# Causal linear attention in a Macaron block: score products of which every second has half its columns, exchanged token halves, and reordered first loads

## What was changed

Inside an odd chunk of 128 tokens the two halves of 64 tokens change places on the partitions; for this every transfer of x or of the output is split in three, one for the even chunks and two for the halves of the odd ones. A key half that lies later in its chunk has no earlier query to serve, so from the second pair of a sequence on its product takes only the 64 queries of its own half. The part of the scores that is then not written holds old, non-negative values of the first pair. The mask therefore becomes a minimum with 0 or the largest float32, with a second pattern for odd chunks that GpSimd builds at the start. The first loads of x go out on both queues, ahead of the weights, and each of the three weights has a semaphore of its own.

```diff
+        def token_parts(dram, sbuf, first, last):
+            d, s = dram.rearrange("(c p) d -> p c d", p=P), sbuf
+            even, odd = slice(first, last, 2), slice(first + 1, last, 2)
+            return [(d[:, even, :], s[:, even, :]),
+                    (d[0:HEAD, odd, :], s[HEAD:P, odd, :]),
+                    (d[HEAD:P, odd, :], s[0:HEAD, odd, :])]
...
+        X0_PARTS = [part for g in range(2) for part in token_parts(x[0], x_in, g * NH, (g + 1) * NH)]
         def _(sp):
             sp.dma_start(ffn_w_sb[:], ffn_w).then_inc(ffn_w_loaded, 16)
-            sp.dma_start(w_raw[:, 2, :], Wv).then_inc(w_loaded, 16)
+            for dram, sbuf in X0_PARTS[3:]:
+                sp.dma_start(sbuf, dram).then_inc(x0_loaded, 16)
+            sp.dma_start(w_raw[:, 2, :], Wv).then_inc(w_loaded[0], 16)
+            sp.dma_start(w_raw[:, 1, :], Wk).then_inc(w_loaded[1], 16)
+            sp.dma_start(w_raw[:, 0, :], Wq).then_inc(w_loaded[2], 16)
             for i, v in enumerate((ln1_g, ln1_b, ln2_g, ln2_b)):
                 sp.dma_start(gb[:, i:i + 1], v.rearrange("(d o) -> d o", o=1)).then_inc(gb_loaded, 16)
-            sp.dma_start(w_raw[:, 1, :], Wk).then_inc(w_loaded, 16)
-            sp.dma_start(w_raw[:, 0, :], Wq).then_inc(w_loaded, 16)
...
             for g in range(2):
                 sp.wait_ge(tail_out_set, g + 1)
-                sp.dma_start(out[B - 1].rearrange("(c p) d -> p c d", p=P)[:, g * NH:(g + 1) * NH, :],
-                             x2[:, HALF[g]].rearrange("p (c d) -> p c d", c=NH)).then_inc(x3_stored, 16)
+                for dram, sbuf in token_parts(out[B - 1], x2[:].rearrange("p (c d) -> p c d", c=NC),
+                                              g * NH, (g + 1) * NH):
+                    sp.dma_start(dram, sbuf).then_inc(x3_stored, 16)
...
-            pool.memset(causal[:], 1.0).then_inc(fills, 1)
+            pool.memset(causal[:, 0, :], LARGEST).then_inc(fills, 1)
...
+            pool.memset(causal[0:HEAD, 1, HEAD:P], 0.0).then_inc(consts, 1)
...
+            pool.memset(causal[HEAD:P, 1, 0:HEAD], LARGEST).then_inc(consts, 1)
...
+            pool.tensor_copy(causal[0:HEAD, 1, 0:HEAD], causal[0:HEAD, 0, 0:HEAD]).then_inc(consts, 1)
...
+            pool.tensor_copy(causal[HEAD:P, 1, HEAD:P], causal[HEAD:P, 0, HEAD:P]).then_inc(consts, 1)
...
                 for c in range(NC):
-                    t = slice(c * P, (c + 1) * P)
-                    for h in range(2):
+                    for h in ((0, 1), (1, 0))[c % 2]:
+                        t = queries_after(b, p, c, h)
                         s, to = slice(c * P + h * HEAD, c * P + (h + 1) * HEAD), slice(h * HEAD, (h + 1) * HEAD)
                         for e in range(2):
                             r = slice(e * HEAD, (e + 1) * HEAD)
                             last = pe.matmul(sc[e][to, t], kT[r, p % 2, s], qT[r, p % 2, t], start=True, stop=True)
...
+            def queries_after(b, p, c, h):
+
+                later = h == (c + 1) % 2
+                if p > 0 and later:
+                    return slice(c * P + h * HEAD, c * P + (h + 1) * HEAD)
+                return slice(c * P, (c + 1) * P)
...
-                act.dma_start(x_in[:], x[a].rearrange("(c p) d -> p c d", p=P)).then_inc(x_loaded, 16)
+                for dram, sbuf in token_parts(x[a], x_in, 0, NC):
+                    act.dma_start(sbuf, dram).then_inc(x_loaded, 16)
...
                 m = (2, 1, 0)[i]
-                act.wait_ge(w_loaded, 16 * 3)
+                act.wait_ge(w_loaded[i], 16)
...
-                    dve.tensor_tensor(probs[:, e, :, :], sc[e][:].rearrange("p (n t) -> p n t", t=P),
-                                      causal[:].unsqueeze(1).to_broadcast([P, NC, P]), ALU.mult).then_inc(masked, 1)
+                    dve.tensor_tensor(probs[:, e, :, :].rearrange("p (m n) t -> p m n t", n=2),
+                                      sc[e][:].rearrange("p (m n t) -> p m n t", n=2, t=P),
+                                      causal[:].unsqueeze(1).to_broadcast([P, NC // 2, 2, P]),
+                                      ALU.min).then_inc(masked, 1)
...
+            dve.wait_ge(consts, 6)
             dve.wait_ge(ffn_w_loaded, 16)
```

More of the change, by code:

```diff
@@ L31 @@
 AUG = HEAD + 2
+LARGEST = float(np.finfo(np.float32).max)
 FRONT_AND_BACK = ["wo", "ffn1_T", "ffn1", "mlp_T", "gelu0", "gelu1", "gelu2", "gelu3", "wf2",
@@ L83, in sem @@
             return ctx.enter_context(nc.semaphore(name))
+        def token_parts(dram, sbuf, first, last):
[4 more added lines that the diff above has]
+                    (d[HEAD:P, odd, :], s[0:HEAD, odd, :])]
         ident = sb("ident", [P, P])
-        causal = sb("causal", [P, P])
+        causal = sb("causal", [P, 2, P])
         neg_half = sb("neg_half", [P, NC])
@@ L160, in macaron_kernel @@
         kv = ks[:, 0:(NC - 1) * AUG].rearrange("p (c n) -> p c n", c=NC - 1)
-        w_loaded = sem("w_loaded")
+        w_loaded = [sem(f"w_loaded{i}") for i in range(3)]
         back_w_loaded = sem("back_w_loaded")
@@ L235, in store @@
                 sp.wait_ge(mx_drained, turn.mx("ffn2"))
-                sp.dma_start(out[turn.back].rearrange("(c p) d -> p c d", p=P),
-                             x2[:].rearrange("p (c d) -> p c d", c=NC)).then_inc(x3_stored, 16)
+                for dram, sbuf in token_parts(out[turn.back], x2[:].rearrange("p (c d) -> p c d", c=NC), 0, NC):
+                    sp.dma_start(dram, sbuf).then_inc(x3_stored, 16)
             store(turn_at(1))
@@ L244, in _ @@
                 sp.wait_ge(tail_out_set, g + 1)
-                sp.dma_start(out[B - 1].rearrange("(c p) d -> p c d", p=P)[:, g * NH:(g + 1) * NH, :],
-                             x2[:, HALF[g]].rearrange("p (c d) -> p c d", c=NH)).then_inc(x3_stored, 16)
-            sp.wait_ge(x3_stored, 16 * (B + 1))
+                for dram, sbuf in token_parts(out[B - 1], x2[:].rearrange("p (c d) -> p c d", c=NC),
+                                              g * NH, (g + 1) * NH):
+                    sp.dma_start(dram, sbuf).then_inc(x3_stored, 16)
+            sp.wait_ge(x3_stored, 16 * 3 * (B + 1))
         @block.gpsimd
@@ L258, in _ @@
                                pattern=[[-1, P]], channel_multiplier=1).then_inc(consts, 1)
-            pool.affine_select(out=causal[:], in_=causal[:], compare_op=ALU.is_ge, fill=0.0, base=0,
+            pool.affine_select(out=causal[:, 0, :], in_=causal[:, 0, :], compare_op=ALU.is_ge, fill=0.0, base=0,
                                pattern=[[1, P]], channel_multiplier=-1).then_inc(consts, 1)
+            pool.wait_ge(consts, 2)
+            pool.memset(causal[0:HEAD, 1, HEAD:P], 0.0).then_inc(consts, 1)
+            pool.wait_ge(consts, 3)
+            pool.memset(causal[HEAD:P, 1, 0:HEAD], LARGEST).then_inc(consts, 1)
+            pool.wait_ge(consts, 4)
+            pool.tensor_copy(causal[0:HEAD, 1, 0:HEAD], causal[0:HEAD, 0, 0:HEAD]).then_inc(consts, 1)
+            pool.wait_ge(consts, 5)
+            pool.tensor_copy(causal[HEAD:P, 1, HEAD:P], causal[HEAD:P, 0, HEAD:P]).then_inc(consts, 1)
+            pool.wait_ge(consts, 6)
             pool.memset(neg_half[:], -0.5).then_inc(fills, 1)
@@ L287, in residual_sum @@
                 if not (isinstance(c, int) and c == 0):
-                    pool.wait_ge(x3_stored, c * 16)
+                    pool.wait_ge(x3_stored, c * 48)
                 pool.wait_ge(x1_kept, c + 1)
@@ L333, in _ @@
             inverse_root("ln2", B + 1, chunks(1))
-            pool.wait_ge(x3_stored, (B - 1) * 16)
+            pool.wait_ge(x3_stored, (B - 1) * 48)
             for g in range(2):
@@ L500, in scores @@
                             last = pe.matmul(sc[e][to, t], kT[r, p % 2, s], qT[r, p % 2, t], start=True, stop=True)
-                            if c == NC - 1 and h == 1:
+                            if c == NC - 1 and h == 0:
                                 last.then_inc(scored, 1)
@@ L813, in iteration @@
                         copy_from_mx(turn, "ffn2_T", uT)
[L815 to L818, removed]
+            for dram, sbuf in X0_PARTS[:3]:
+                act.dma_start(sbuf, dram).then_inc(x0_loaded, 16)
             copy_w_hi(0)
@@ L978, in iteration @@
                 if a is not None:
-                    dve.wait_ge(x_loaded, a * 16)
+                    dve.wait_ge(x_loaded, a * 48)
                     statistics("ffn1", a + 2, x_rows)
@@ L1032, in _ @@
             for g in range(2):
-                dve.wait_ge(x0_loaded, 16 * 2)
+                dve.wait_ge(x0_loaded, 16 * 6)
                 statistics("ffn1", g + 1, x_rows, halves[g])
```

## The computation

```python
x = x + 0.5 * (_layernorm(x) @ sign(weight).T)
# attention block, on _layernorm(x); its result is added to x
    h = _layernorm(x, ln1_g, ln1_b)
    Q, K = phi(h @ Wq), phi(h @ Wk)         # phi(x) = elu(x) + 1, so both are positive
    V = h @ Wv
    S, z = cumsum(K outer V), cumsum(K)     # over the tokens: causal
    x = x + ((Q . S) / max(Q . z, 1e-6)) @ Wo
    x = x + gelu(_layernorm(x, ln2_g, ln2_b) @ Wf1) @ Wf2
x = x + 0.5 * (_layernorm(x) @ sign(weight).T)
```

## Baseline

| | |
|---|---|
| time, median of 3 runs | 581.16 us (580.53 to 581.28) |
| time of the profiled execution | 581.1 us |
| its span | 579.4 us |
| TensorE matmuls busy | 544.9 us (94%) |
| VectorE busy | 371.5 us (64%) |
| ScalarE busy | 314.5 us (54%) |
| GpSimd busy | 78.8 us (14%) |
| load of x for one sequence, 256 KB | 2.9 us from issue to landing |
| loads of Wv, Wk, Wq, 512 KB each | 3.9, 5.5 and 6.4 us from issue to landing |

### Its profile

The page is one execution under the profiler, slowest core; times in us unless marked ns, Lnnn a source line. Parts: engine busy times, 40 slices in busy tenths (PEclk is TensorE's granted clock), DMA queues, the critical chain, the costliest instruction groups (busy, mean ns, idle before and its releaser), DMA issues.

```text
span 579.4 us, 19339 instructions
## 1 busy us (share of the span) xinstructions
PE 544.9 (94%) x8557; PEld 466.8 (81%) x8557; DVE 371.5 (64%) x1053; ACT 314.5 (54%) x619; POOL 78.8 (14%) x125
## 2 busy tenths in 40 slices
PE   2799999999999999999999999999999999999976
PEld 1588889887897879878898878978788788988865
DVE  3679755956578654967559574695648773484832
ACT  3565564755547653674726646475544756366322
POOL 2403000300013000310004000030002200010021
PEclk9999999999999999999999999999999999999987
DMA  6000000001000010000100010000100000000000
GB/s 204 18 3 3 6 16 2 3 1 38 3 2 2 2 38 2 3 1 3 38 2 2 1 39 2 3 2 2 38 1 3 2 2 21 2 2 2 21 0 19
DMA packets 11427, 8.12 MB, mean 14 GB/s; under 512 B 976, under 2 KB 10832, under 8 KB 11344
## 3 DMA queue, kind: packets, MB, share of 16 engines
q1 hardware_dynamic: 7104, 4.79, 2.8%
q10 hardware_dynamic: 4240, 2.10, 1.2%
HBM read 4.79 MB, written 2.10 MB: 12 GB/s over the span
## 4 chain that ended last, share of the span: by engine, by line
PE 83%; ACT 7%; DVE 6%; DMA 1%; issue 1%; SPq 1%; POOL 0%; POOLq 0%; DVEq 0%
PE avs L527 11%; PE sc L500 10%; PE pr_k L408 10%; PE mx L377 9%; PE pr_q L408 7%; PE ks L461 5%; PE sc L408 4%; PE mx L399 4%; PE avs L408 4%; PE ks L482 3%; PE avs L517 3%; PE pr_k L468 3%; PE mx L357 3%; PE mx L364 2%; DVE probs L905 2%; PE mx L388 2%
## 5 line engine op out<-in xcount | busy, mean ns | idle before, releaser
L905 DVE TENSOR_TENSOR probs<-sc,causal 128x512 f32<-128x512 f32 x128 | 82.4, 685 | 12.5 <-PE sc L500 11.7
L889 DVE SCALAR_TENSOR_TENSOR kT<-e_k,r_k 128x512 f32<-128x512 f32 x64 | 46.6, 729 | 65.8 <-ACT r_k L726 65.6
L763 ACT ACTIVATE oT<-ks 128x512 f32<-128x512 f32 x63 | 37.8, 600 | 87.4 <-PE ks L461 87.4
L527 PEld LDWEIGHTS avs<-v_aug,probs 128*64 128x64 f32 x2048 | 65.5, 137 | 12.0 <-issue 9.4
L527 PE MATMUL avs<-v_aug,probs 128*64 128x65 f32 x2048 | 74.5, 225 | 0.1
L500 PE MATMUL sc<-qT,kT 64*64 64x128 f32 x2048 | 70.7, 275 | 0.0
L500 PEld LDWEIGHTS sc<-qT,kT 64*64 64x64 f32 x2048 | 55.2, 132 | 13.4 <-issue 10.0
L725 ACT ACTIVATE e_k<-pr_k 128x512 f32<-128x512 f32 x64 | 38.3, 598 | 33.1 <-PE pr_k L408 32.4
L377 PE MATMUL mx<-wo_sb,oT 128*128 128x128 f32 x448 | 52.3, 275 | 0.0
L377 PEld LDWEIGHTS mx<-wo_sb,oT 128*128 128x128 f32 x448 | 51.7, 192 | 0.6
L889 DVE SCALAR_TENSOR_TENSOR qT<-e_q,r_q 128x512 f32<-128x512 f32 x64 | 43.8, 685 | 6.3 <-ACT r_q L731 6.3
(11 more groups left out here) (180 smaller groups left out, 1053.3 us busy)
## 6 DMA issues: line engine op xcount, KB each, us to landing
x_in<-in_L_attn_x ACTq DMA_DIRECT2D x7, 256.0 KB, 2.9
out<-x SPq DMA_DIRECT2D x7, 256.0 KB, 2.3
w_raw<-in_L_attn_Wv SPq DMA_DIRECT2D x1, 512.0 KB, 3.9
w_raw<-in_L_attn_Wk SPq DMA_DIRECT2D x1, 512.0 KB, 5.5
w_raw<-in_L_attn_Wq SPq DMA_DIRECT2D x1, 512.0 KB, 6.4
wo_sb<-in_L_attn_Wo SPq DMA_DIRECT2D x1, 512.0 KB, 7.4
x_in<-in_L_attn_x ACTq DMA_DIRECT2D x2, 128.0 KB, 3.5
geluT<-in_L_attn_Wf SPq DMA_DIRECT2D x1, 256.0 KB, 7.7
```

Source lines behind the costliest of these rows:

```text
L527: last = pe.matmul(av_rows[r, e, c, 0:HEAD + 1], probs[:, e, c, r], v_aug[:, c, p, e, 0:HEAD + 1], start=False, stop=(c == NC - 1), skip_g ...
L889: dve.scalar_tensor_tensor(to[:, p % 2, :], e[:], 1.0, r[:], ALU.min, ALU.add).then_inc(phi_set, 1)
L905: dve.tensor_tensor(probs[:, e, :, :], sc[e][:].rearrange("p (n t) -> p n t", t=P), causal[:].unsqueeze(1).to_broadcast([P, NC, P]), ALU.m ...
```

## Measured

Faster: a run takes 1.5% less time than it did.

The changed kernel takes 571.61 us (571.27 to 572.29, 4 runs), the kernel before 580.85 us on the same chip: a ratio of 0.9845 (0.9827 to 0.9863), 9.2 us or 1.6% faster. The profiled execution of the changed kernel took 572.29 us, with a span of 570.5 us.

A forecast was written before the change was run, and what follows sets the result against it. TensorE was taken to set the pace, with 83% of the chain that ended last (score product 10%). Sum: 581.2 - 10.1 (scores) - 2.4 (start) + 1.7 (stores) = 570.4 us; predicted 570.5 us, range 566.5 to 575.5 us.

The forecast's parts named there:

- the main mechanism: Score products: columns, not instruction count, hold them back; halving every second product, alternating halves, leaves each quadrant three quarters of its columns.
- The size of one group: Score group of 32 instructions: 0.92 us falls toward 0.69 us by columns; 0.18 us taken off, as overlap is imperfect.
- its floor: Score group: the instruction pace of 22 ns, read from the next group, gives a floor of 0.70 us.
- The count of 56: Scores: 56 of 64 pairs get shorter products, each gaining 0.18 us, 10.1 us in all.
- The head: Start: with a semaphore for each weight, ScalarE's copy of Wv is over before it turns to the first rows; 2.4 us less.
- The extra loads of x fall in ScalarE's idle time: ScalarE's queue: the added loads of x fall in its idle time; no term in the sum.
- The tail: End: six stores instead of two on one queue, at 0.43 us an issue; four more, 1.7 us longer.
- The way to the other side: Scores: quadrants do not overlap, nothing gained; split transfers and waits cost 2 us at either end: 583 us; slower 0.03.

## Review

### Why the prediction was right, and where its terms were off

Forecast were 570.5 us, in a range of 566.5 to 575.5 us, and faster at 0.94; measured 571.61 us. The total and the main mechanism held; two terms and one step did not, and that the total came so close is in part luck, as their errors went against each other.

1. **The main cause: shorter score products, spread evenly over the array.** This step was right. The change halves the columns of every second score product and alternates the half of the array on which it falls. With full 128-column products put back and all else left changed, the kernel took 579.71 us, 0.9983 of the time before. With as many short products, but always on the same half of the array (which leaves some scores out), it took 579.24 us and the gain was gone as well. So about 8 of the 9.2 us come from the shorter products. The four 64x64 parts work at the same time, the fullest sets the length of the group, and by alternation each streams 384 columns instead of 512.

2. **The size of one group was under-stated, its floor was wrong.** The prediction took 0.18 us off each group of 32 score instructions and called 22 ns an instruction a floor, read from the group behind the scores. That reading set two unlike times side by side: 0.92 us is from the first score matmul to the next group, 0.53 us runs to the end of the last matmul of the group behind; to the start of its own next group it is 0.46 us, 19 ns for each of 24. Measured is 0.20 us off (0.92 to 0.72 us), and with all products at 64 columns (which leaves out more of the scores) the same 32 instructions took 0.52 us, 16 ns each. So no floor was reached. The group behind streams 65 columns three times over in each part, and columns explain its time too: by the scores' rule, 0.20 us for 128 columns and 0.12 us beside them, 195 columns make an estimate of 0.42 us, against the 0.46 us (299.31 to 299.77 us).

3. **The count of 56 was too high; this is the term that missed.** The prediction multiplied by all 56 shorter groups, because the scores were on the chain that ended last: 10.1 us. From the first scores to the last addition into the output the kernel gained 7.85 us, or 39 times 0.20 us. Where another engine's work ends later than the scores, TensorE only waited longer. Each sequence goes through pairs 0 to 7, and the steps between their scores show it. From pair 4 to pair 5 ScalarE loads a table and computes the Gelu: in the six middle sequences that step kept its 12.23 us, and the wait for the Gelu grew from 0.39 to 0.59 us. From pair 3 to pair 4 they gained 0.10 us, as the group behind the scores waited for VectorE's update of the running state and came after 0.78 us. Four of the last sequence's steps and one of the first's gained 0.02 us or less, and the first sequence's step from pair 4 grew by 0.20 us, with TensorE waiting 0.30 us for the running state. What held two of these steps is not shown.

4. **The head gave more than forecast, and then lost some.** Forecast: 2.4 us, since ScalarE's copy of Wv no longer waits for all weights and is over when the first rows of x are transposed. That step held: the copy ended at 7.83 us, the transposes at 7.94 us. The first V projection started 3.40 us earlier. The prediction left out that x itself lands earlier: the first statistics started at 4.58 us instead of 5.78 us. In the kernel before, with the split waits alone, the projection started 2.56 us earlier and the kernel took 578.07 us against 581.00 us; the x loads in front add about 0.84 us.

5. **"The extra loads of x fall in ScalarE's idle time" was wrong for the first sequence.** There the loads of the next x are issued late, once VectorE is done with the old one, and the copies of V queue behind them. Timelines of ScalarE, before and after:

```profile
22.30 0.37 ACTq L697 DMA_DIRECT2D x_in<-in_L_attn_x  x1
...
22.72 1.09 ACT L738 ACTIVATE v_aug<-sc 128x512 f32<-128x512 f32 x2 [3.56 <-DVE y L878]
```

```profile
18.90 1.72 ACTq L728 DMA_DIRECT2D x_in<-in_L_attn_x  x3
...
20.67 1.09 ACT L769 ACTIVATE v_aug<-sc 128x512 f32<-128x512 f32 x2 [4.90 <-issue]
```

   The first copy of V starts 3.79 us behind the first V projection before and 5.14 us behind it after, 1.35 us more, and the stretch from there to the first scores grew from 12.18 to 12.66 us. The chain that ended last shows which engine set this stretch (start us, us, what; before, then after):

```profile
18.93 2.90 PE sc L408 x6
21.83 1.28 PE pr_k L408 x3
```

```profile
18.90 0.38 ACTq L728
...
19.31 0.65 ACTq L728
...
19.99 0.63 ACTq L728
...
20.67 1.09 ACT v_aug L769 x2
```

   Before, it was TensorE with its projections, at about half their later rate for the first 5.7 us; after, it is the three issues and the copies behind them. So the loads took over from another limit, which is why 1.35 us became 0.48 us. That the two extra issues cause this was read from the traces and not tried by itself. Two runs come near: with the early projections slow for the same 2.9 us or so, the stretch was 12.65 us with three loads (the kernel whose short products all fall on one half of the array) and 11.31 us with one (the kernel before with split waits). In all kernels here with three loads it was 12.65 to 12.69 us, however long the projections ran slowly. In later sequences the loads cost nothing: the step from pair 7 to the next sequence, which holds them, still gained 0.19 us.

6. **The tail.** Forecast +1.7 us for four more issues of 0.43 us in a row; measured +1.87 us from the last addition to the end (2.70 to 4.57 us). With two last stores in place of six (which leaves token halves exchanged in the output) it went back to 2.66 us. This term held.

By spans: -3.40 + 0.48 - 7.85 + 1.87 = -8.90 us, against a forecast of -10.8 us. The head, too small by 0.5 us net, made up for part of the scores, too large by 2.3 us.

The way to the other side that the prediction named, products that do not overlap, did not come about. A loss of the whole gain does exist in another guise: where the short products all fall to one half of the array they buy nothing.

### What to carry to other kernels

When small matmuls share the array, count the streamed columns of each part: the fullest part sets the time, so a saving must be dealt out evenly, here by exchanging token halves in every second chunk. What that costs in extra transfers should fall where no engine waits behind their issue. Before multiplying a gain by its count, compare the steps of one period: a share of the chain that ended last is no promise that the chain stays on that engine once it is faster. At the ends, look at who waits for which semaphore and how many transfers are issued in a row.

### What the runs showed of the hardware

- A group of 16 products of 64x64 tiles in float32 (32 instructions) took 0.92, 0.72 and 0.52 us for 512, 384 and 256 columns in each part.
- Most issues of a load or store took 0.35 to 0.65 us of the issuing engine's queue, and size did not set it (one load of 512 KB: 0.43 us; six last stores of 32 and 64 KB: 3.29 us). In the changed kernel some took longer while ScalarE's and SyncE's queues issued at the same time, up to 1.66 us (at 269.06 us).
- The first projections run slowly though the profile's granted clock reads 1.00 there (18.9 to 24.4 us). In the kernel before:

```profile
19.50 0.63 PE L408 MATMUL sc<-w_hi,xn_lo 128*128 128x512 f32 x1
...
25.33 0.39 PE L408 MATMUL avs<-w_hi,xn_lo 128*128 128x512 f32 x1
```

  Passes of 512 columns start every 0.43 us at first and every 0.23 us from 24.6 us on; 512 in 0.43 us is 1.2 columns a nanosecond, which fits the 1.2 GHz level and not the granted 1.00. The steady stream begins at 18.93 us in the kernel before and the rate rises at about 24.6 us; it is 15.53 and 20.6 us after the change, and 16.37 and 19.3 us with the split waits alone. So the number of slow passes differs from execution to execution, and with a single load of x the stretch from the first V projection to the first scores took 12.18 us in the first of these and 11.31 us in the last.
